# Moving one small scaling, one load and the work at the end of an eight-core transformer block

**Profile.** One profiled execution on the slowest core, in us unless ns is written; L12 is line 12 of the kernel. 1 busy time (PEld: TensorE's weight loads), 2 busy tenths in 40 slices (PEclk: granted clock), 3 DMA queues, 4 the chain that ended last, 5 costly groups with the idle time before them and its releaser, 6 DMA issues.

```text
span 336.2 us, 5842 instructions; the slowest of 8 cores (327.2 to 336.2 us)
## 1 busy us (share of the span) xinstructions
PE 292.8 (87%) x2140; PEld 238.6 (71%) x2140; DVE 264.8 (79%) x410; ACT 215.1 (64%) x332; POOL 169.4 (50%) x204
## 2 busy tenths in 40 slices
PE   6999869998697688999998999999898899498596
PEld 6876758998465466677777777777676667398496
DVE  3485995878737999999999999999999999612322
ACT  1747304252468878978978977897897878713132
POOL 3573832486566577667657656756565100012113
PEclk9999978999979999999999999999999999879979
DMA  5999400000003996998998999899799799970001
GB/s 129 314 340 279 166 2 0 19 1 2 1 0 58 176 179 105 202 175 163 199 170 153 180 195 160 162 194 171 145 209 177 134 196 193 192 134 2 0 32 33
DMA packets 137532, 44.88 MB, mean 133 GB/s; under 512 B 133600, under 2 KB 136416, under 8 KB 136864
## 3 DMA queue, kind: packets, MB, share of 16 engines
q1 hardware_dynamic: 137216, 44.38, 67.6%
q10 hardware_dynamic: 288, 0.14, 0.1%
HBM read 10.43 MB, written 0.52 MB: 33 GB/s over the span
## 4 chain that ended last, share of the span: by engine, by line
DVE 40%; PE 16%; POOL 13%; DMA 11%; issue 10%; ACT 6%; SPq 2%; DVEq 0%; ACTq 0%; POOLq 0%
DVE split L1299 17%; DVE low_max L1287 12%; DMA x<-in_x 7%; POOL xn L938 7%; PE s_pair L635 3%; PE pair L544 2%; DVE q_lo L799 2%; DMA pT_odd<-split 2%; DVE xn L404 2%; DMA pT_even<-split 2%; PE pre_bank L544 2%; ACT prob L1056 2%; POOL wo_lo L505 2%; PE pre_bank L635 1%; PE pair L676 1%
## 5 line engine op out<-in xcount | busy, mean ns | idle before, releaser
L1299 DVE SCALAR_TENSOR_TENSOR split<-prob,rec,split 128x1024 f16<-128x1024 f32 x64 | 97.6, 1525 | 2.7 <-ACT split L1064 2.6
L1064 ACT ACTIVATE split<-prob,rec 128x1024 f16<-128x1024 f32 x64 | 72.9, 1140 | 2.8 <-DMA pT_even<-split 1.8
L951 POOL TENSOR_TENSOR lowered<-total,lower 128x1 f32<-128x1 f32 x64 | 26.7, 418 | 59.8 <-ACT prob L1056 57.9
L1056 ACT ACTIVATE prob<-pre_bank,low_max 128x1024 f32<-128x1024 f32 x32 | 35.7, 1115 | 18.0 <-DVE low_max L1287 17.4
L1056 ACT ACTIVATE prob<-s_pair,low_max 128x1024 f32<-128x1024 f32 x32 | 35.5, 1110 | 11.5 <-DVE low_max L1287 11.4
L1287 DVE TENSOR_REDUCE low_max<-pre_bank 128x1 f32<-128x1024 f32 x32 | 38.7, 1210 | 2.8 <-PE pre_bank L1425 2.8
L1287 DVE TENSOR_REDUCE low_max<-s_pair 128x1 f32<-128x1024 f32 x32 | 38.8, 1212 | 1.9 <-PE s_pair L1425 1.9
L1425 PE MATMUL pre_bank<-kst_hi,q_lo 128*128 128x512 f32 x64 | 22.8, 438 | 15.0 <-ACT prob L1056 14.3
L1425 PE MATMUL s_pair<-kst_hi,q_lo 128*128 128x512 f32 x64 | 23.4, 446 | 3.7 <-ACT prob L1056 3.6
L1425 PEld LDWEIGHTS pre_bank<-kst_hi,q_lo 128*128 128x128 f32 x64 | 9.5, 188 | 21.8 <-issue 14.6
L607 POOL TENSOR_TENSOR h_lo<-hid,h_hi 128x512 fp32r<-128x512 f32 x10 | 15.5, 1547 | 14.7 <-ACT h_hi L582 14.6
(11 more groups left out here) (226 smaller groups left out, 860.1 us busy)
## 6 DMA issues: line engine op xcount, KB each, us to landing
qn_raw<-in_qn SPq DMA_DIRECT2D x2, 1024.0 KB, 15.6
ow_raw<-in_ow SPq DMA_DIRECT2D x1, 2048.0 KB, 22.1
kvu<-in_kvu SPq DMA_DIRECT2D x1, 1024.0 KB, 11.1
qp_raw<-in_qp SPq DMA_DIRECT2D x1, 1024.0 KB, 22.0
dn_raw<-in_dn SPq DMA_DIRECT2D x1, 768.0 KB, 15.1
x<-in_x SPq DMA_DIRECT2D x2, 256.0 KB, 4.1
gu_raw<-in_gu SPq DMA_DIRECT2D x2, 256.0 KB, 7.2
gu_raw<-in_gu SPq DMA_DIRECT2D x1, 512.0 KB, 8.2
```

Of the source, the lines that this page charges most:

```text
L951: nc.gpsimd.tensor_tensor(lowered[n % 2][:, b:b + 1], total[n % 2][:, b:b + 1], lower[:, :], ALU.mult).then_inc(at.lowered, 1)
L1056: nc.scalar.activation(prob[i % PROB_BUFS][:, :], S_PAIR[i % 2], ACT.Exp, bias=low_max[n % 2][:, b:b + 1], accum_out=total[n % 2][:, b:b + ...
L1064: nc.scalar.activation(split[i % SPLIT_BUFS][:, 0, :], prob[i % PROB_BUFS][:, :], ACT.Copy, scale=rec[n % 2][:, b:b + 1]).then_inc(at.phi, 1)
L1299: nc.vector.scalar_tensor_tensor(split[i % SPLIT_BUFS][:, 1, :], prob[i % PROB_BUFS][:, :], rec[n % 2][:, b:b + 1], split[i % SPLIT_BUFS][ ...
```

**Starting point.**

| what | value |
|---|---|
| time, median of 3 runs | 336.09 us (334.78 to 336.54) |
| the profiled execution | 338.01 us, span of its slowest core (core 2) 336.2 |
| spans of cores 0 to 7 | 328.5, 328.5, 336.2, 327.9, 328.0, 327.9, 327.2, 330.4 us |
| busy in the span of core 2 | PE 292.8, VectorE 264.8, ScalarE 215.1, GpSimd 169.4 us |
| mean granted TensorE clock | 0.969 to 0.984 on all cores |

**Task.**

```python
x = x + 0.5 * ffn(layernorm(x), gate_w, up_w, down_w, gate_s, up_s, down_s)
x = x + attention(layernorm(x), q_w, kv_down_w, ln_g, ln_b, kv_up_w, out_w)
x = x + 0.5 * ffn(layernorm(x), ...)
...
# ffn: hdn = silu((x @ gate_w.T) * gate_s) * ((x @ up_w.T) * up_s);  (hdn @ down_w.T) * down_s     704 hidden
# attention: 16 heads; q = [128 features, 64 rotated]
# kvc = x @ kv_down_w.T = [latent 64, rotary key 64]; kv = (layernorm(latent) * ln_g + ln_b) @ kv_up_w.T
# probs = softmax(q . k / sqrt(192)); out = (probs @ v) @ out_w.T
```

**Change tried.**

1. GpSimd's `lower_total` and the constant `lower` go. VectorE scales the sum itself, with a `tensor_scalar` on 128x1 ahead of the reciprocal, once `at.e` is there, and the reciprocal waits for that result (`at.lowered`, now VectorE's own). GpSimd's `turn_queries` waits for the remainder of its slot (`at.plo`, done + 1) where it waited for the scaled sum of the next block.
2. The second half of x is issued ahead of the key-down weights.
3. `value_terms` moves behind the first `ffn_hidden` of chunk two, `sum_values` and `value_row` behind the fifth.
4. The end is reordered on three queues. TensorE makes `second_up` 0 to 3 in a row, then both parts of context NG-2, output NG-3, and so on; ScalarE makes `context_high(NG - 3)` ahead of the first gate; VectorE makes `context_low(NG - 3)` ahead of the first hidden product.

```diff
@@ -271,7 +271,6 @@
-        lower = sbuf(top, "lower", [P, 1])
@@ -818,8 +817,8 @@
                         sp.dma_start(dn_raw[:, :, :], dn_in).then_inc(ld.dn, 16)
                 sp.dma_start(qp_raw[:, :, :, :], qp_in).then_inc(ld.qp, 16)
+                sp.dma_start(x[:, CT:, :], x_dram[:, CT:, :]).then_inc(ld.x[2], 16)
                 sp.dma_start(kvd_raw[:, :, :], kvd_in).then_inc(ld.kvd, 16)
-                sp.dma_start(x[:, CT:, :], x_dram[:, CT:, :]).then_inc(ld.x[2], 16)
                 sp.dma_start(cs[:, :, :, :], rope_in[:, 0:CT, :, :]).then_inc(ld.cs, 16)
@@ -851,12 +850,11 @@
                 nc.gpsimd.memset(eps[:, :], EPS).then_inc(pr.consts, 1)
                 nc.gpsimd.memset(mhalf[:, :], -0.5).then_inc(pr.consts, 1)
-                nc.gpsimd.memset(lower[:, :], 1.0 / RAISE).then_inc(pr.consts, 1)
...
-                pool.wait_ge(pr.consts, 3)
+                pool.wait_ge(pr.consts, 2)
                 norm_root(pool, 0)
@@ -931,7 +929,7 @@
                             pool.wait_ge(pr.wo_hi, N_FOLD)
                             pool.wait_ge(pr.wo_lo, N_FOLD)
-                    pool.wait_ge(at.lowered, done + 2)
+                    pool.wait_ge(at.plo, done + 1)
                     raw = raw_queries(n)
@@ -944,24 +942,14 @@
                     pool.wait_ge(at.turn, done + 1)
 
-                def lower_total(n, b):
-
-                    i = block(n, b)
-                    pool.wait_ge(at.e, i + 1)
-                    nc.gpsimd.tensor_tensor(lowered[n % 2][:, b:b + 1], total[n % 2][:, b:b + 1], lower[:, :], ALU.mult
-                                            ).then_inc(at.lowered, 1)
-
                 output_weights_low(pool, 3)
                 pool.wait_ge(pr.wo_lo, N_FOLD)
                 for n in range(NG):
                     for b in range(HG):
-                        lower_total(n, b)
-                        if n or b:
-                            g, k = divmod(block(n, b) - 1, TURNS)
-                            if g + LEAD_Q < NG:
-                                turn_queries(g + LEAD_Q, k)
+                        g, k = divmod(block(n, b) - 1, TURNS)
+                        if 0 <= g < NG - LEAD_Q:
+                            turn_queries(g + LEAD_Q, k)
                         if (n, b) == (SECOND_NORM, 2):
-                            pool.wait_ge(at.lowered, block(n, b) + 1)
                             norm_root(pool, LAST)
@@ -1108,21 +1096,18 @@
                         norm_high(act, LAST)
                 round_off(NG - 1, HG - 1)
-                second_gate(act, 0, 0)
                 context_high(NG - 3)
-                second_gate(act, 0, 1)
-                second_hidden_high(act, 0, 0)
-                second_gate(act, 0, 2)
-                second_hidden_high(act, 0, 1)
-                second_gate(act, 0, 3)
-                second_hidden_high(act, 0, 2)
+                for j in range(4):
+                    second_gate(act, 0, j)
+                    if j:
+                        second_hidden_high(act, 0, j - 1)
                 context_high(NG - 2)
+                second_hidden_high(act, 0, 3)
                 second_gate(act, 0, 4)
-                second_hidden_high(act, 0, 3)
+                second_hidden_high(act, 0, 4)
                 second_gate(act, 0, 5)
-                second_hidden_high(act, 0, 4)
+                second_hidden_high(act, 0, 5)
                 context_high(NG - 1)
-                second_hidden_high(act, 0, 5)
                 norm_high(act, LAST + 1)
@@ -1244,9 +1229,7 @@
                 query_weights_low(dve, 3)
                 norm_apply(dve, 3)
-                value_terms()
                 norm_low(dve, 2)
-                sum_values()
                 norm_low(dve, 3)
@@ -1263,11 +1246,12 @@
                         norm_low(dve, KEYS + 1)
                     ffn_hidden(dve, 1, j)
+                    if j == 0:
+                        value_terms()
                     if j == 1:
                         scale_values()
                     if j == 2:
                         fold_values()
-                        value_row()
                         latent_stats(dve, 0)
@@ -1275,6 +1259,9 @@
                         values_high(dve, 0)
                         low_queries(dve, nc.vector, 0)
+                    if j == 4:
+                        sum_values()
+                        value_row()
                 rotate(1)
@@ -1289,6 +1276,9 @@
 
                     i = block(n, b)
+                    dve.wait_ge(at.e, i + 1)
+                    nc.vector.tensor_scalar(lowered[n % 2][:, b:b + 1], total[n % 2][:, b:b + 1], 1.0 / RAISE, None, ALU.mult
+                                            ).then_inc(at.lowered, 1)
                     dve.wait_ge(at.lowered, i + 1)
@@ -1359,11 +1349,9 @@
                         norm_low(dve, LAST)
                 remainder(NG - 1, HG - 1)
-                second_hidden(dve, 0, 0)
                 context_low(NG - 3)
-                second_hidden(dve, 0, 1)
-                second_hidden(dve, 0, 2)
-                second_hidden(dve, 0, 3)
+                for j in range(4):
+                    second_hidden(dve, 0, j)
                 context_low(NG - 2)
@@ -1549,24 +1537,21 @@
                         norm_transpose(pe, LAST)
                 context(NG - 3, 1)
-                second_up(pe, 0, 0)
-                second_up(pe, 0, 1)
-                output(NG - 3)
-                second_up(pe, 0, 2)
+                for j in range(4):
+                    second_up(pe, 0, j)
                 context(NG - 2, 0)
                 context(NG - 2, 1)
-                second_up(pe, 0, 3)
+                output(NG - 3)
+                second_up(pe, 0, 4)
                 second_down(pe, 0, 0)
-                output(NG - 2)
-                second_up(pe, 0, 4)
-                second_down(pe, 0, 1)
                 second_up(pe, 0, 5)
-                second_down(pe, 0, 2)
                 context(NG - 1, 0)
                 context(NG - 1, 1)
-                second_down(pe, 0, 3)
+                output(NG - 2)
+                second_down(pe, 0, 1)
+                second_down(pe, 0, 2)
                 output(NG - 1)
-                for j in range(4, MT):
+                for j in range(3, MT):
                     second_down(pe, 0, j)
```

More of the change, by code:

```diff
@@ L977, in _ @@
                 act.dma_start(scales[:, :, :], scales_in).then_inc(ld.scale, 16)
-                act.wait_ge(pr.consts, 3)
+                act.wait_ge(pr.consts, 2)
                 nc.scalar.activation(exp_ready[:, :], eps[:, 0:1], ACT.Silu)
```

**Predicted.** The prediction took one late core to set the time, and in the loop VectorE to lead with all other engines close behind. Its terms: 338.0 - 6.5 - 5.5 - 8.0 = 318.0 us, range 311 to 326.

**Effect.** Change in run time: -4.9%.

The changed kernel took 319.55 us in the median of 4 runs (317.99 to 320.84), the kernel before 336.31 beside it (334.78 to 337.12): ratio 0.9505, interval 0.9449 to 0.956. The forecast was 318, from 311 to 326. The profiled execution took 317.99; its slowest core is now core 7. Medians in this text are of all runs, those with a late core too, but without the few in which the granted clock of one die was disturbed.

What follows compares the result with a forecast made beforehand.

Steps and rivals of the forecast that it cites:

- Cost of the scaling: Attention loop, VectorE: one added operation on 128x1 and its self-wait, 0.18 us a block, 0.72 a group.
- half of a further collision: Attention loop: the scaling itself held by GpSimd's product in two tight slots, 0 to 0.38 us a group, middle 0.19 taken.
- rival (a): Attention loop: the scaling meets GpSimd in tight slots, or remainders still meet products; +5, 323 us; chance 0.17.
- part 1: Attention loop: sums scaled on VectorE, GpSimd's query work after each remainder; -6.5 us, from -10 to -1.
- last three groups: End of the attention loop, no query work: +0.72 us each, +2.2, perhaps half hidden behind waits for transposes, so +1.1.
- Rival (b): Attention loop: the transposes become the bound, a group can't be under 11.7 us; +4, 322 us; chance 0.12.
- Part 2: Ahead of the loop: x before the key-down weights, value terms moved; late core -5.5 us (-7 to 0), usual core +0.8.
- rival (c): Ahead of chunk two: the late core stays late, x's landing moving too little; +4 to +5, 323 us; chance 0.1.
- +0.8 on every core: Chunk two: the moved value product (1.2 us) delays the own rows' normalising, 0.4 of it covered; +0.8 us.
- Part 3: End of the kernel: new order removes TensorE's wait ahead of output NG-3; -8.0 us, bounds -4 and -9.5.
- Rival (e): End: the stall comes back one step later, up 4 waiting for a gate; 3 of 8 us stay, 321; chance 0.08.
- Rival (d): Attention loop: late hand-over makes all four GpSimd products of a group meet the following remainder; +44, 360 us; chance 0.03.

Runs made afterwards that it cites:

- e4: The changed kernel with the old gate: GpSimd's product waits again for the scaled sum of the next block, not for the remainder; 327.71 us.
- e6: The changed kernel with a small power operation on 128x2, and a wait for it, ahead of each of GpSimd's query products; 344.82 us.
- e12: The changed kernel with only the high half of the probabilities sent through the transposing DMA, the context reading it in place of the low half; 312.99 us.
- e1: The kernel before with only the sums scaled on VectorE and GpSimd's query work behind the remainders; 325.28 us.
- e11: The kernel before with only the second half of x issued ahead of the key-down weights, value terms staying; 330.40 us in 12 runs.
- e5: The changed kernel with only the second half of x put back behind the key-down weights; 317.70 us.
- part 2 alone: The kernel before with only the second half of x ahead of the key-down weights and the value terms moved into chunk two; 332.24 us.
- e9: The changed kernel with idle transposes on TensorE in its three long waits (16, 12 and 18); 316.18 us.
- e10: The kernel of e9 with the value work placed anew in chunk two and among the statistics; 315.12 us.

**Why the prediction held, and where it didn't.**

- **What bounds it, and the collision.** Right: the product and the remainder exclude each other, release 0.18 before the end, and the maximum is free of it; e4 and e6 show it from two more sides.
- **Cost of the scaling.** 0.18 a block: 0.143 + 0.034 = 0.177. The half of a further collision, 0.19 a group, was charged for nothing (e6), so rival (a) is out. The Trainium skill, page "SBUF — State Buffer", section "Who interferes with whom", says that tensor_scalar can enter a mode that takes the shared port pair; at one column nothing was held (e6).
- **Size of part 1.** -6.5 for the loop; the slowest core shows -6.4, but that is chance: a core's median is -8.1, and core 7 lost to transposes what the others won. The period, forecast at 11.49, is 11.40 to 11.62, but two terms in it are off and partly cancel. Where nothing waits for a transpose a group takes 11.24 (e12), 0.25 less than forecast, and 0.19 of that is the collision charged for nothing. The waits for transposes take back 2.7 to 5.3, where I had put 1. Two terms beside it were mis-sized as well. The last three groups got nothing of the 1.1 that I added: from the last low part of the queries to the last remainder core 0 needs 24.1 before and 23.9 after, and 22.7 in e12, so that waits for transposes stand over it. And the 0.8 of the first block lies ahead of the first remainder, not in the loop: in e1 three cores got there 53.2 us after the start of chunk two instead of 54.1.
- **Rival (b).** Half true: the transposes aren't the bound, but they keep the loop 2.7 to 5.3 us above what VectorE needs. Of the signs of being wrong that the prediction names, this one came up: ScalarE's rounding waits for transposes through the loop. My argument, three steps of 2.47, gives 9.9 against 11.5, and says nothing of a late single one.
- **Part 2.** The slowest core gained 7.9 at the first remainder (core 2 before, core 7 after, which started chunk two ahead of all others; 7.5 against the median), forecast 5.5, and rival (c) is out. I had left the normalising caught until 41.54 and TensorE busy until 44.15; in the changed kernel the normalising was caught on no core, and chunk two started by 41.7. The step that failed is that x's earlier landing, 0.4 us, was not added and the whole cure was laid to the value terms: either edit alone cures it (e11, and e5 as far as it goes). The other one is "+0.8 on every core": 1.8 (part 2 alone, 54.1 to 55.9), 0.9 of it the normalising that met GpSimd and 0.5 the sum ahead of the last hidden product, which I had covered with a wait; the last 0.4 is open.
- **Part 3.** -8.0; measured -7.3 in the median, and on core 7, 22.4 to 16.6, -5.7: there the condition that I named, a clock lowered by the new wait, came true (2.23 us of it, not 1.4), and on no other core. Rival (e) did not.
- **Rival (d).** Far away as forecast, but overpriced: I let all four products of a group meet the next remainder by 1.05 each, 4.2 in all. In e6 they do so by 0.7, 0.7, 0.4 and 0.4, so the group is 2.1 longer, and against the kernel before the loop grew by 18.8, not 44. The 360 was also added up wrongly: 338.0 + 44 - 13.5 makes 368.5.
- **The sum.** The three terms make -20.0, and the slowest core did go from 336.2 to 316.2. That is luck: part 2 gave 2.4 more than forecast there, part 3 2.3 less. I subtracted everything from one execution with a late core, and kept 318 for a median that has one too. That held, as late cores were in all four runs; where none is late the kernel before takes 329.8 to 331.8, and the change is worth some 11, not 17 us.

**What to carry to other kernels.**

Where two engines share something exclusively, look for the order in which they arrive, not for their mean times: hundredths decide who is held, and a hand-over "when the other one ends" is robust where "at about the same time" is not. Before you cure a slow core, see whether it is slow in every execution, and ask of each of the edits whether it alone would do. A wait of 2 us on TensorE costs more than its length when the clock falls behind it, which one core of eight showed at the last context; idle transposes in such waits kept the clock up, but what they give back has to be measured to the end, as a later stage can take part of it.

**What I hadn't expected of the hardware.**

- An operation of GpSimd that is held behind a VectorE remainder gets in ahead of VectorE's next operation that reads and writes SBUF alone: `q_lo` 1.78 instead of 0.68 us in 12 groups (e4). The maximum and `context_low`, which read PSUM, kept their 1.22 and 0.42 there.
- A tensor_scalar on 128x1 ran at 0.14 us in the midst of a GpSimd product that held a remainder for 0.7 (e6); GpSimd's own operation on 128x1 took 1.05 beside a remainder (the kernel before).
- The mean granted clock was 0.999 or 1.00 on every core with 46 idle transposes in three waits (e9, e10; 0.978 to 0.995 without), and cores then agreed to 0.1 us from the start of chunk two to the first remainder.
